# Causal attention in an eight-layer transformer kernel: the mask as a bf16 product in PSUM, the scale in the copy of the queries, softmax reading PSUM

**Profiler page.** One profiled execution on the slowest core, in us unless ns is written; L12 is line 12 of the kernel. 1 busy time (PEld: TensorE's weight loads), 2 busy tenths in 40 slices (PEclk: granted clock), 3 DMA queues, 4 the chain that ended last, 5 costly groups with the idle time before them and its releaser, 6 DMA issues.

```text
span 1541.8 us, 19555 instructions
## 1 busy us (share of the span) xinstructions
PE 1316.4 (85%) x6744; PEld 960.6 (62%) x6744; DVE 1119.3 (73%) x2692; ACT 556.5 (36%) x1343; POOL 336.8 (22%) x288
## 2 busy tenths in 40 slices
PE   3589986898768987799779999998979797978998
PEld 2246653565445754376668888887464646567887
DVE  6897678776788677968477777777565647467776
ACT  1254453363444642364322322322424241412222
POOL 0121012011111001210345454460010101045451
PEclk9799998999999998899889999998999999979999
DMA  9500000000000000000371111110000000001100
GB/s 299 179 8 1 1 1 1 8 0 1 1 0 8 1 1 0 1 1 1 79 191 41 51 42 50 51 46 6 4 4 4 4 4 4 1 1 51 51 20 27
DMA packets 59381, 48.03 MB, mean 31 GB/s; under 512 B 6896, under 2 KB 56464, under 8 KB 58672
## 3 DMA queue, kind: packets, MB, share of 16 engines
q1 hardware_dynamic: 59312, 47.15, 10.4%
HBM read 46.09 MB, written 1.05 MB: 31 GB/s over the span
## 4 chain that ended last, share of the span: by engine, by line
PE 73%; DVE 18%; ACT 5%; issue 2%; POOL 1%; DMA 1%; SPq 0%; DVEq 0%; ACTq 0%; POOLq 0%
PE bank L659 54%; PE bank L835 7%; PE bank L997 4%; ACT pairs L1064 2%; PE bank L820 2%; PE bank L990 1%; DVE pairs L546 1%; PE bank L785 1%; PE bank L684 1%; DVE pairs L1341 1%; DVE pairs L1334 1%; DVE pairs L1335 1%; PE bank L976 1%; DVE pairs L1497 1%; DVE pairs L1512 1%
## 5 line engine op out<-in xcount | busy, mean ns | idle before, releaser
L659 PE MATMUL bank<-parts 128*128 128x512 f32 (+1 forms) x2400 | 428.3, 341 | 20.4 <-DVE arena L1686 11.9
L659 PEld LDWEIGHTS bank<-parts 128*128 128x128 f32 x2400 | 375.7, 193 | 72.8 <-DVE arena L1686 12.8
L594 POOL TENSOR_TENSOR pairs<-pairs,neg_half 128x1 f32<-128x1 f32 x104 | 60.2, 578 | 846.5 <-DVE pairs L1342 846.5
L659 PE MATMUL bank<-arena,pairs 128*128 128x512 f32 (+3 forms) x640 | 221.8, 493 | 24.4 <-ACT pairs L1064 16.5
L1064 ACT ACTIVATE pairs<-bank 128x512 f32<-128x512 f32 (+4 forms) x272 | 144.0, 553 | 259.0 <-PE bank L659 67.4
L659 PE MATMUL bank<-pairs 128*128 128x128 f32 (+1 forms) x704 | 171.6, 386 | 32.5 <-DVE pairs L546 20.4
L1718 DVE SCALAR_TENSOR_TENSOR x_sb<-bank,arena,x_sb 128x256 f32<-128x256 f32 x400 | 165.8, 476 | 20.8 <-PE bank L659 19.4
L659 PEld LDWEIGHTS bank<-arena,pairs 128*128 128x128 f32 (+1 forms) x640 | 110.8, 181 | 108.7 <-issue 67.8
L659 PEld LDWEIGHTS bank<-pairs 128*128 128x128 f32 x704 | 99.5, 202 | 69.5 <-issue 53.4
L562 POOL TENSOR_TENSOR parts<-arena,ones 128x768 fp32r<-128x768 f32 x50 | 93.2, 1865 | 200.5 <-PE bank L659 192.7
L1211 ACT ACTIVATE pairs<-bank 128x512 f32<-128x512 f32 x100 | 59.9, 599 | 195.8 <-PE bank L659 195.8
(11 more groups left out here) (175 smaller groups left out, 1649.0 us busy)
## 6 DMA issues: line engine op xcount, KB each, us to landing
arena<-L_ffn_weg SPq DMA_DIRECT2D x32, 128.0 KB, 2.2
arena<-L_ffn_weu SPq DMA_DIRECT2D x32, 128.0 KB, 2.3
arena<-L_ffn_wed SPq DMA_DIRECT2D x32, 128.0 KB, 2.4
arena<-L_ffn_W SPq DMA_DIRECT2D x2, 1024.0 KB, 5.8
arena<-ctx SPq DMA_DIRECT2D x16, 128.0 KB, 2.3
arena<-L_xattn_Wq SPq DMA_DIRECT2D x1, 2048.0 KB, 13.8
arena<-L_xattn_Wo SPq DMA_DIRECT2D x1, 2048.0 KB, 18.2
arena<-L_ffn_wq SPq DMA_DIRECT2D x1, 2048.0 KB, 11.0
```

What stands on the lines that cost most here:

```text
L594: ins = pool.tensor_tensor(w.st[:, 2:3], w.st[:, 1:2], neg_half[:, 0:1], ALU.pow)
L659: ins = pe.matmul(o, l, r, start=(k == 0), stop=(k == len(pairs) - 1))
```

**Timings so far.**

| | us |
|---|---|
| time, median of 3 (1544.25 to 1546.52) | 1545.63 |
| the profiled execution's own time | 1543.62 |
| its span in the trace | 1541.8 |
| TensorE busy | 1316.4 (85%) |
| VectorE busy | 1119.3 (73%) |
| ScalarE busy | 556.5 (36%) |
| GpSimd busy | 336.8 (22%) |

**Task.**

```python
q = (x @ wq).reshape(B, S, HQ, D).transpose(0, 2, 1, 3)      # HQ = 16, D = 128
k = (x @ wk).reshape(B, S, HKV, D).transpose(0, 2, 1, 3)     # HKV = 4
v = (x @ wv).reshape(B, S, HKV, D).transpose(0, 2, 1, 3)
...
scores = jnp.einsum('bhqd,bhkd->bhqk', q, k) / jnp.sqrt(jnp.float32(D))
causal = jnp.tril(jnp.ones((S, S), dtype=bool))
scores = jnp.where(causal, scores, jnp.float32(-1000000000.0))
attn = jax.nn.softmax(scores, axis=-1)
o = jnp.einsum('bhqk,bhkd->bhqd', attn, v).transpose(0, 2, 1, 3).reshape(B, S, HQ * D)
x = resid + o @ wo
```

**Modification.** In `l1f` only, each 128x128 score block is opened by a bf16 product of the identity with a mask that holds 0 or about -1e30, and the f32 score product accumulates onto it. The factor 1/sqrt(128) moves to ScalarE's copy of the turned queries. The pass of VectorE that scaled and masked a group is gone; maxima and exponentials read the PSUM bank. So the bank comes free, for the scores two groups on, after the exponentials and not after the maxima, and the exponentials wait until the old contents of their part of `w.big2` have been turned. The vector engine's count of linked steps in `l1f` falls from 20 to 16. The merge strings of TensorE, VectorE, ScalarE and GpSimd are others, in both phases.

```diff
@@ MERGE: all strings of pe, dve, act, pool replaced (interleaving of the two threads)
...
-        mask1, bound1, cos1, sin1 = take(P), take(P), take(P), take(P)
+        mask1, bound_raw, cos1, sin1 = take(P), take(P // 2), take(P), take(P)
+        bound1 = bound_raw.bitcast(BF16)
...
-        THREAD_LINKS = (dict(l0x=13, l0f=26, l1x=8, l1a=21, l1f=20), dict(l2x=9, l2f=8, l3x=14))
+        THREAD_LINKS = (dict(l0x=13, l0f=26, l1x=8, l1a=21, l1f=16), dict(l2x=9, l2f=8, l3x=14))
...
                     if j >= 2:
-                        pe.wait_ge(st("gqa_max", p), gth(L, i, 4, j - 2))
+                        pe.wait_ge(st("gqa_max" if L == "l1x" else "gqa_exp", p), gth(L, i, 4, j - 2))
                     for r in range(4):
-                        ins = mm(b[SCORE_BANK[j % 2]][:, r * P:(r + 1) * P],
-                                 [(w.big1[:, (4 * j + r) * P:(4 * j + r + 1) * P], w.kT[:, j, :])])
+                        o = b[SCORE_BANK[j % 2]][:, r * P:(r + 1) * P]
+                        q, k = w.big1[:, (4 * j + r) * P:(4 * j + r + 1) * P], w.kT[:, j, :]
+                        if L == "l1f":
+                            pe.matmul(o, ident_bf[:], bound1, start=True, stop=False)
+                        ins = pe.matmul(o, q, k, start=(L == "l1x"), stop=True)
...
                 def project(j):
                     if j == 0:
-                        pe.wait_ge(st("gqa_max", p), gth(L, i, 4, 2))
+                        pe.wait_ge(st("gqa_max" if L == "l1x" else "gqa_exp", p), gth(L, i, 4, 2))
...
-                qs, ks = (qn1[:, 0:1], kn1[:, 0:1]) if L == "l1x" else (1.0, 1.0)
+                qs, ks = (qn1[:, 0:1], kn1[:, 0:1]) if L == "l1x" else (float(HD) ** -0.5, 1.0)
...
                 def exps(j):
                     act.wait_ge(st("gqa_max", p), gth(L, i, 4, j))
+                    if L == "l1f" and j >= 2:
+                        act.wait_ge(st("gqa_pT", p), gth(L, i, 4, j - 2))
                     for r in range(4):
                         k = (j % 2) * 512 + r * P
-                        ins = act.activation(w.big2[:, k:k + P], w.big2[:, k:k + P], ACT.Exp,
+                        src = w.big2[:, k:k + P] if L == "l1x" else b[SCORE_BANK[j % 2]][:, r * P:(r + 1) * P]
+                        ins = act.activation(w.big2[:, k:k + P], src, ACT.Exp,
...
-                    if j >= 2:
+                    if cross and j >= 2:
                         dve.wait_ge(st("gqa_pT", p), gth(L, i, 4, j - 2))
...
-                    else:
-                        k = K.done(dve.scalar_tensor_tensor(heads(sc), heads(ps[:]), float(HD) ** -0.5,
-                                                            per_head(bound1), ALU.mult, ALU.min))
-                    K.after(k)
-                    dve.tensor_reduce(w.nm[:, j % 2, :], heads(sc), AX, ALU.max, negate=True).then_inc(st("gqa_max", p), 1)
+                        K.after(k)
+                    elif j >= 2:
+                        dve.wait_ge(st("gqa_exp", p), gth(L, i, 4, j - 2))
+                    dve.tensor_reduce(w.nm[:, j % 2, :], heads(sc if cross else ps[:]), AX, ALU.max, negate=True)\
+                        .then_inc(st("gqa_max", p), 1)
...
-        "c_causal": np.where(row >= colm, 3e38, -1e9),
+        "c_causal": np.where(row >= colm, 0, 0xF149).astype(np.uint16).view(np.float32),
```

More of the change, by code:

```diff
@@ L40 @@
     pe=(
[L41 to L49, removed]
+        "0111001110001101110010010100110011111110101100100110101100101111100111001001111011101001010001011111"
+        "1010011101110010011010111110001110101100000000001100000000000010011111111110011111111111011001010001"
+        "0110010111001001010000001101101011101011011100101001010011111011101001010000000000011000000000000011"
+        "1010111101010010011101010010111110000011000100000110110111010011010001100111011100001110111000110010"
+        "1000111010111101011000000000001100111000110110000100110100011001110001100010001111100101000010110010"
+        "111010010100001111100011101110011101",
+        "1011011101110101010101011110011111010110101101000100010000010010101010010000011000100000000100110100"
+        "0101001110000000100110111011101111111011010101011011101000001000101001001011001001100010100000100110"
+        "1101111011111110110101010110111100000011000001010011010010011001001000001001011110111011111110110101"
         "010110111101",
@@ L52 @@
     dve=(
[L53 to L57, removed]
@@ L58 @@
-        "00000011101001110000010010100111001101110010",
-        "0001010000000001111111111100000101111001010001001001011001000001111111111100000101111001010001001001"
-        "01100100000111111111110000101011100101000100100101100100000111111111110000100111100101101011",
+        "1101011000100111001011001010101111110001000101101111001101100110111100100011101011000110100000011100"
+        "1011111111101010100011011011011001011101001101111110101100100100110101001100011011011011110100010011"
+        "0110110101000000000101010000101100010100011011111001001100110101101010111001001101111110101100010010"
@@ L61 @@
+        "1110000110100001010010000111010100000011100010011010110001101000000000111010011110010101101100110000"
+        "0110111111001101010010011001100101110101100101000100011011010000001101101010010110000010101010101011"
+        "00110100010110000111001001011001101111001101",
+        "1101010111101111100000000011111001000101100100000110010000000001111111111100000110111001010001001001"
+        "01100100000111111111110000011011101001000100100101100100000111111111110000101011100101101101",
     ),
@@ L62 @@
     act=(
[L63 to L67, removed]
@@ L68 @@
-        "110111101110101011110001110000000000011011101111110100101111",
+        "1100111000101010110100111110111100111101001100010110110010001001010101011111110111110011000110101100"
+        "1000000010101000000111111111101101011111111010000100000000111000010011001111011101111010000111101001"
+        "0000000010011000000101101011011100111011011000010110010100001000001011111101001111000011110100000101"
+        "0011110101000000111000101100110100000111001010110001110001001011110100000001110001111000111100111101",
@@ L69 @@
+        "1011001111111110001110001000001010110000001011000000000001101110111111010010111100011100000000000110"
+        "111011111101001011110001110000000000010111101111110100101111",
     ),
     pool=(
-        "1100111000111111000000110011111100011011011011000000001111110000101101110011000000111111000000111110"
-        "100000110010",
-        "0101000101110100010111010001011101000111",
+        "1010101010111110100000110011111100001010111101010000001111110000001111110000001100111000111000101100"
@@ L74 @@
+        "010011001101",
+        "1010110100010100010111010001011101001011",
     ),
@@ L481, in _ @@
                 load("l1f", t, rows(A["L1_ffn_" + n]))
-            load("l1f", bound1, A["c_causal"])
+            load("l1f", bound_raw, A["c_causal"])
             load("l1f", cos1, A["c_cos"])
```

**Forecast.** In the first phase's causal attention TensorE was taken to bound the kernel, VectorE close behind. Added products 6.5 us, less 5.5 us masking and 5 us earlier starts and interleaving, gave -4 us: 1541.5 us, range 1531 to 1554.

**Outcome.** Change in run time: +1.0%.

| | before | after |
|---|---|---|
| median, us | 1545.26 | 1560.8 (1555.15 to 1566.66) |
| ratio | | 1.0101, 95% interval 1.0062 to 1.0139 |
| profiled execution, us | 1543.62 | 1560.94 |
| span, us | 1541.8 | 1559.0 |
| TensorE busy, us | 1316.4 | 1324.6 |

What follows compares the result with a forecast made beforehand.

Steps and rivals of the forecast that it cites:

- forecast of a small gain: Whole kernel: 6.5 - 5.5 - 5 = -4 us, so 1541.5 us; chance of faster 0.45.
- The first step that failed: TensorE, causal scores of the first phase: 128 added mask products, 61 ns per identity load, 7.8 us, about 6.5 us of the end.
- The second step that failed: Causal attention: dropping 22.0 us of VectorE masking gains about 5.5 us directly, plus 5 us for earlier starts and different interleaving.
- The interleaving: Different interleaving of the threads: counted as gain, within a 5 us allowance shared with later steps starting 0.69 us earlier.
- The rival that the forecast named: Causal attention: scores of groups 2 and 3 wait for exponentials; 16 waits at 0.8 us add 13 us; slower overall, chance 0.30.
- Its second half: TensorE, causal scores: the switch between f32 and bf16 weights may hide none of the identity's load; no separate size.
- Its 1553 us: Whole kernel, slower case: time with part of the 13 us of waits and the unhidden identity loads.
- Maxima and exponentials cost about the same from PSUM: Causal softmax: reading PSUM costs maxima nothing, 0.686 us from SBUF against 0.683 us from PSUM; exponentials stay at 0.39 us.
- the turning of the probabilities to wait less for VectorE: Products behind the causal softmax: later steps start 0.69 us earlier, cutting into TensorE's 13.1 us wait in 256 turns.

**Why the forecast of a small gain was wrong.**

**The main cause.** The mask products of TensorE made the kernel slower. Without them the changed kernel takes 1546.2 us and not 1560.8 us, 14.6 us less; with the old interleaving the same step is 1542.1 against 1556.1 us, 14.0 us. The trace gives the price of one: a block of scores with its mask product follows the next after 0.333 us, one without it after 0.222 us, at the full granted clock. 128 blocks at 0.111 us are 14.2 us. The price and the loss agree by the medians. In single profiled executions the experts of layer 1 start 15.4 us later for the mask products with the new interleaving and 11.7 us later with the old, so whether all or four fifths of the price reaches the end can't be told apart.

**The first step that failed: the size of this term.** The forecast took 61 ns for a product with its weight load, from seven bf16 weight loads in a row that the profile shows as 0.43 us, and made 6.5 us of the 128. The measured loss is 14.6 us, 8.1 us more. The 0.43 us run from the start of the first load to the end of the last, and a load is recorded with some 0.10 us; the trace has the starts 56 ns apart. (Four fifths of 7.8 us are 6.2 us, and not 6.5.) More than the reading, the choice of the row failed: it is the pace of a stream of bf16 pairs, in which each load runs under the product ahead. Here each mask product stands between two f32 score blocks with weights of their own. The block's first score instruction starts 56 ns behind the mask product, and its second starts 165 ns behind the first and not 112 ns: 56 and 53 ns, close to the 111 ns. The identity's load is hidden. In a row of score instructions the f32 loads start 0.11 us apart, each under an f32 product of the same pace; the first f32 load behind a mask product starts with it and has only 56 ns of product ahead of it. That the array waits for the rest of this load fits these starts; no run tested it. The Trainium skill, page "TensorE: Matmul & The Clock Gate", section "Back-to-back issue gap", gives some 81 ns for one pair of weight load and product in a stream at 128 columns; by it the 128 would be an estimate of 10.4 us. The trace shows 56 ns for the eight bf16 pairs in a row and 111 ns for a mask product between f32 products, and the measurement decides.

**The second step that failed: the gain.** The forecast counted 5.5 us for the dropped masking pass of VectorE, a quarter of its 22.0 us, and 5 us more for earlier starts and the new interleaving, 10.5 us in all. All of the change but the mask products gave nothing: 1546.2 us against 1545.3 us, a ratio of 1.0007 (0.9993 to 1.0020). That is 11.4 us missed, more than on the mask products.

With the old interleaving and no mask products, all else of the new attention brought 1545.3 down to 1542.1 us: 3.2 us, or 4.3 us by the ratio of 0.9972. In the profiled executions only 0.6 us of it shows ahead of the experts of layer 1. Adding up the pieces of the chain of the kernel before, the pass lies on it for 2.7 of its 22.0 us. The average share of an engine on the chain is not that of one line. What was freed on VectorE went into waiting for scores. Ahead of the masking pass VectorE had stood idle 12.4 us. Ahead of the causal maxima it stood 14.5 us with the old interleaving and no mask products, 27.7 us with the new interleaving and none, and 36.3 us in the changed kernel. The first two of these:

```profile
L1570 DVE TENSOR_REDUCE pairs<-bank 128x4 f32<-128x512 f32 x32 | 21.8, 688 | 14.5 <-PE bank L811 14.4
...
L1570 DVE TENSOR_REDUCE pairs<-bank 128x4 f32<-128x512 f32 x32 | 21.8, 688 | 27.7 <-PE bank L811 27.6
```

**The interleaving was given the wrong sign.** The forecast counted it among the 5 us of gain. With the new attention and no mask products it costs 4.1 us (1546.2 against 1542.1 us, intervals of the ratios apart); with them 4.7 us, where the intervals overlap. It depends on what it is laid over: on the attention of before the same strings cost 14.6 us by the medians, and the masking pass lies on that kernel's chain for 8.8 us and not 2.7. Put back in the first turn alone, the old order won 9.9 us at the first causal attention, 3.0 us at the second, and 0.6 us of that were left at the end of the phase. Without the mask products the experts of layer 1 start at 785.6 us with the new interleaving and 785.1 us with the old, one profiled execution each, so most of the 4.1 us would lie behind them; where, stays open.

One way to add up the change is 1545.3 - 3.2 (new attention without the masks) + 4.1 (interleaving) + 14.6 (mask products) = 1560.8 us. The first two terms depend on which comes first: with the interleaving first they are +14.6 and -13.7 us, so that in the new interleaving the new attention without masks is worth far more. Their sum, +0.9 us, and the 14.6 us of the mask products stay.

**The rival that the forecast named was not the cause, though the kernel did become slower.** It feared that the scores of later groups would wait for the exponentials, which hold the bank longer. With that wait put into the kernel before, and nothing else, it took 1545.17 us, a ratio of 1.0002 (0.9992 to 1.0011). Its second half, that the switch between f32 and bf16 weights might hide none of the identity's load, had the place wrong but was right that the switch costs: the identity's load is hidden, and 53 ns are lost behind the first f32 score instruction. Its 1553 us are nearer to the measured 1560.8 than the forecast is, but by a wait of 13 us that cost nothing: that is luck.

**What was right, and what only looks so.** Maxima and exponentials cost about the same from PSUM (0.689 and 0.384 us against 0.686 and 0.393 us from SBUF), and TensorE had most of the chain. The forecast had the exponentials' row from SBUF alone, so this much was a guess that held. It also expected the turning of the probabilities to wait less for VectorE once the pass was gone, and it did: 6.2 us in the changed kernel against 13.1 us before. But that came with the interleaving. With the old one the wait is 12.0 us, with or without mask products, and on the attention of before the new one brings it to 8.4 us. The scale in the copy was not tried by itself.

**What to carry to other kernels.**

A small product slipped between others is priced by how much the pace of its neighbours changes, in a stretch at full clock, and not by the pace of a stream of its own kind. Here work moved to the engine that has 73% of the chain was paid nearly whole by the medians. For work taken from the other engine, add up what that very line has on the chain before counting on a share: 2.7 us there against 3.2 us won with the old interleaving, 8.8 against 13.7 us with the new. That orders the two cases and is no exact price. Test an order of work together with the code that it was laid for; the same strings cost 4 us on one attention and 15 us on another.

**What the runs showed of the hardware.**

A bf16 product of 128 columns with its own weight load, between f32 products, cost 111 ns at the full clock: 56 ns up to the next start, and 53 ns between the two f32 instructions behind it. Eight such bf16 products in a row started 56 ns apart. An f32 block of 128x128 is two instructions 112 ns apart. Weight loads of bf16 are recorded with 100 ns each in the changed kernel; the Trainium skill, page "TensorE: Matmul & The Clock Gate", section "LDWEIGHTS (loading the stationary operand)", has a load at columns / 1.2 in ns, by which 128 columns would be an estimate of 107 ns. The bf16 record is near that; f32 loads of as many columns ahead of the scores are recorded with 196 ns. ScalarE's exponentials took 384 ns from PSUM and 393 ns from SBUF in the changed kernel, but 397 and 394 ns in the one with the old interleaving, so no difference stands. The read of their running sum took 32 ns longer behind a source in PSUM by the group's mean, and 45 ns longer with the old interleaving (the first of these lines of the changed kernel holds the new form):

```profile
L1169 ACT ACTIVATION_READ_ACCUMULATOR pairs<-bank,pairs 128x1 f32 x128 | 28.6, 223 | 0.0
...
L1169 ACT ACTIVATION_READ_ACCUMULATOR pairs<-pairs 128x1 f32 x128 | 24.4, 191 | 0.0
```
